# The first eight heads' scores from plain fp32 products with the other head's rows zeroed

**Trace summary.** How to read it: one execution, slowest core, us unless ns; L and a number is a source line. 1 busy time by engine, 2 the same in 40 slices (tenths; PEclk the granted TensorE clock), 3 DMA queues, 4 the chain that set the end, 5 groups by cost and what they waited for, 6 DMA issues and landing times.

```text
span 98.9 us, 1876 instructions; the slowest of 8 cores (95.8 to 98.9 us)
## 1 busy us (share of the span) xinstructions
PE 85.0 (86%) x682; PEld 64.3 (65%) x682; DVE 53.4 (54%) x117; ACT 44.1 (45%) x75; POOL 55.1 (56%) x74
## 2 busy tenths in 40 slices
PE   0009996999799799999979989999999999999990
PEld 0006863765466577555447657566998999999980
DVE  4143370395984700689598464677877734042521
ACT  5002118504440373745365383897747662445100
POOL 7820205996688036859479383478087768553100
PEclk9999999999965557999999999999999999999999
DMA  1799736599944990031300795000000000000032
GB/s 53 91 173 325 170 113 216 165 389 290 343 172 143 258 263 31 0 109 34 82 0 3 142 125 64 0 0 7 0 0 0 0 0 7 0 0 0 7 137 69
DMA packets 7416, 9.84 MB, mean 99 GB/s; under 512 B 720, under 2 KB 5552, under 8 KB 7408
## 3 DMA queue, kind: packets, MB, share of 16 engines
q1 hardware_dynamic: 7408, 9.73, 36.8%
HBM read 4.98 MB, written 0.52 MB: 56 GB/s over the span
## 4 chain that ended last, share of the span: by engine, by line
PE 67%; DMA 11%; ACT 6%; DVE 5%; issue 3%; POOL 2%; SPq 2%; DVEq 0%; ACTq 0%
PE banks L823 9%; PE banks L797 7%; PE banks L883 5%; DMA QKS<-QK 5%; PE banks L837 5%; PE banks L788 4%; PE banks L854 4%; PE banks L874 4%; PE banks L790 4%; PE banks L789 4%; PE banks L918 4%; PE banks L917 4%; PE banks L916 4%; DMA X<-x 4%; PE banks L858 4%
## 5 line engine op out<-in xcount | busy, mean ns | idle before, releaser
L734 DVE TENSOR_REDUCE M<-banks 128x2 f32<-128x288 f32 (+1 forms) x32 | 16.5, 567 | 9.0 <-PE banks L858 8.9
L643 ACT ACTIVATE P<-banks 128x800 f32<-128x800 f32 x16 | 12.9, 834 | 10.8 <-PE banks L874 10.7
L573 POOL TENSOR_SCALAR_AFFINE_SELECT P<-P 128x224 f32<-128x224 f32 (+1 forms) x32 | 12.2, 409 | 8.7 <-ACT P L643 8.7
L478 POOL TENSOR_TENSOR IN<-GU,IN 128x512 fp32r<-128x512 f32 x7 | 9.1, 1302 | 9.4 <-ACT IN L595 9.4
L823 PE MATMUL banks<-TAPS,ROWS 32*128 32x384 f32 (+2 forms) x40 | 10.0, 597 | 0.4 <-DVE QK L679 0.4
L781 PE MATMUL banks<-ID,Z 128*128 128x128 f32 x16 | 3.3, 331 | 7.5 <-DVE Z L726 7.5
L837 PE MATMUL banks<-ZT,WQK 128*128 128x256 f32 x32 | 8.4, 416 | 0.9 <-ACT ZT L595 0.9
L916 PE MATMUL banks<-Y,WGUh 128*128 128x256 f32 x32 | 9.2, 288 | 0.0
L788 PE MATMUL banks<-WD,IN 128*128 128x256 f32 x32 | 9.1, 286 | 0.0
L764 DVE TENSOR_TENSOR GU<-GU,banks 128x512 f32<-128x512 f32 x8 | 5.4, 683 | 6.9 <-PE banks L918 5.6
L790 PE MATMUL banks<-WD,IN 128*128 128x256 f32 x32 | 9.0, 282 | 0.0
(11 more groups left out here) (68 smaller groups left out, 183.1 us busy)
## 6 DMA issues: line engine op xcount, KB each, us to landing
QKS<-QK SPq DMA_DIRECT2D x12, 256.0 KB, 3.9
OVERD<-over_down SPq DMA_DIRECT2D x2, 512.0 KB, 6.0
WP<-W SPq DMA_DIRECT2D x8, 128.0 KB, 4.3
TAPS<-points SPq DMA_DIRECT2D x1, 640.0 KB, 5.6
X<-x SPq DMA_DIRECT2D x4, 128.0 KB, 4.6
WQK<-wqk SPq DMA_DIRECT2D x2, 256.0 KB, 6.5
out<-X SPq DMA_DIRECT2D x4, 128.0 KB, 1.8
TAPS<-points SPq DMA_DIRECT2D x1, 384.0 KB, 8.0
```

What stands on the lines that cost most here:

```text
L643: nc.scalar.activation(P[:, g % 2, 2 * (n % 2):2 * (n % 2) + 2, :], pair(what, t, n)[:, :, 0:SW], ACT.Exp, scale=SCALE).then_inc(exp_done, 1)
L734: i = nc.vector.tensor_reduce(out=M[:, t, n // HP, it, :, n % HP], in_=pair(what, t, n)[:, :, cols], axis=AX.X, op=ALU.max, negate=True)
```

**Old kernel.**

| what | us |
|---|---|
| median of 3 runs | 101.67 (99.71 to 103.2) |
| the profiled execution's own time | 100.64 |
| its span, slowest core (core 5) | 98.9 |
| spans of the other cores | 95.8 to 97.6 |
| TensorE busy on core 5 | 85.0 (86%) |
| VectorE, ScalarE, GpSimd busy | 53.4, 44.1, 55.1 |
| mean granted TensorE clock, core 5; other cores | 0.948; 0.982 to 0.999 |
| DMA | 9.84 MB in 7416 packets |

**Task.**

```python
def attn(x, wq, wk, wv, wo):          # b 16, s 256, d 256
    q, k, v = ((x @ w.T).reshape(b, s, 16, 16) for w in (wq, wk, wv))
    scores = jnp.einsum('bihd,bjhd->bhij', q, k) * 16 ** -0.5
    scores = jnp.where(idx[None, :] - idx[:, None] > 16, -jnp.inf, scores)
    out = jnp.einsum('bhij,bjhd->bihd', jax.nn.softmax(scores, axis=-1), v)
    return out.reshape(b, s, d) @ wo.T

def ffn(x, gate_cp, up_cp, down_cp):  # inner width 1024
    gate_w, up_w, down_w = (spline_reconstruct(cp) for cp in (gate_cp, up_cp, down_cp))
    return (silu(x @ gate_w.T) * (x @ up_w.T)) @ down_w.T

x = x + attn(layernorm(x), wq, wk, wv, wo)
x = x + ffn(layernorm(x), gate_cp, up_cp, down_cp)
```

**Patch.** For turn 0, heads 0 to 7 (the first half, tokens `scores1.0.0` to `.3` and `scores2.0.0` to `.3`), q and k are projected with weight columns in another order (`by_group`): each group of 32 partitions holds two heads on alternate rows. ScalarE writes the projection to `QD` scaled by a 0/1 column, VectorE writes it again with the other column, so that each copy has one head's rows and zeros for the other. The score products are fp32 over 32 rows of `QD`. No high and low parts are made for this half, and its three `qk_rows` transfers are gone. Maxima go from `MTD` with a plane of ones into the zero rows of `QD`. The order lists are new on every engine; `x.0.1` is issued ahead of `ident`, five of the six `heat` tokens and the `pace` tokens are gone, and `wqk` has a third block of 256 KB.

```diff
+        def direct(t, n):
+            return t == 0 and n < HP
+        def rows_of_group(n, a):
+            r = 64 * a + 32 * (n % 2)
+            return slice(r, r + 32)
...
     # sync, maxima
+                    if direct(t, n * HP):
+                        sp.wait_ge(ones_filled, 1)
+                        for e in range(2):
+                            sp.dma_start(QD[1 - e:128:32, e, :, :], MTD[HP * e:HP * e + HP, :, :]).then_inc(m_loaded[t][n], DMA)
...
     # scalar, qk
-                    if t:
+                    if direct(t, n * HP):
+                        act.wait_ge(ident_loaded, DMA)
+                        nc.scalar.activation(QD[:, 0, :, :], halves(bank(what, t, n)), ACT.Copy, scale=ID[:, 128:129]).then_inc(qk_high, 1)
+                        continue
+                    if t and n:
...
     # vector, qk
+                    if direct(t, n * HP):
+                        ts(QD[:, 1, :, :], halves(bank(what, t, n)), ID[:, 129:130], None, ALU.mult).then_inc(qk_low, 1)
+                        continue
...
     # tensor, qk
-                    pe.wait_ge(wqk_loaded[n], DMA)
+                    m = 2 if direct(t, n * HP) else n
+                    pe.wait_ge(wqk_loaded[m], DMA)
...
     # tensor, scores1 (scores2 alike, with k and q exchanged)
-                    pe.wait_ge(qk_loaded[t][n // HP], N_QK)
+                    if direct(t, n):
+                        pe.wait_ge(*((qk_low if n // 2 else qk_high), 1))
+                    else:
+                        pe.wait_ge(qk_loaded[t][n // HP], N_QK)
...
-                            mm(pr[:, a, c:c + w], QKS[r, t, n, 0, it * 128:(it + 1) * 128], QKS[r, t, n, 1, 0:w],
+                            q, k = QKS[r, t, n, 0, :], QKS[r, t, n, 1, :]
+                            if direct(t, n):
+                                q, k = (QD[rows_of_group(n, a), n // 2, side, :] for side in range(2))
+                            mm(pr[:, a, c:c + w], q[:, it * 128:(it + 1) * 128], k[:, 0:w],
                                start=it == 1, stop=False, skip_group_check=True)
...
     # gpsimd, fill
-                    nc.gpsimd.memset(QKS[:, t, :, n, :].bitcast(F32), value).then_inc(cleared, 1)
+                    nc.gpsimd.memset(QKS[:, t, 0 if t else HP:NP, n, :].bitcast(F32), value).then_inc(cleared, 1)
...
     # the start of TensorE's order
-        turn1.0.0 heat.0.0 qk.0.0 qk.0.1 pieces.0.0 jumps.0.0 turn1.1.0 qk.1.0 scores1.0.0 qk.1.1 scores1.0.1 heat.0.1
-        scores1.0.2 jumps.0.1 scores1.0.3 pieces.0.1 scores1.0.4 maxima.0.0 scores1.0.5 scores1.0.6 heat.0.2 jumps.0.2
-        pieces.0.2 scores1.0.7 scores2.0.0 scores2.0.1 scores2.0.2 v.0.0 scores2.0.3 scores1.1.0 maxima.0.1 jumps.0.3
+        turn1.0.0 heat.0.0 qk.0.0 qk.0.1 turn1.1.0 scores1.0.0 qk.1.0 jumps.0.0 scores1.0.1 pieces.0.0 scores1.0.2
+        jumps.0.1 scores1.0.3 pieces.0.1 scores1.0.4 scores1.0.5 maxima.0.0 qk.1.1 scores1.0.6 scores1.0.7 jumps.0.2
+        pieces.0.2 scores2.0.0 scores2.0.1 maxima.0.1 v.0.0 scores2.0.2 jumps.0.3 scores1.1.0 scores1.1.1 pieces.0.3
```

More of the change, by code:

```diff
@@ L215, in spline_tables @@
         rows.reshape(128, -1), powers.reshape(128, INTER), over, over_down, turned.reshape(128, -1))]
-PARTS = {"heat": 60, "pace": 4, "turn1": 1, "qk": 2, "v": 1, "scores1": 8, "maxima": 2, "scores2": 8, "select": 8, "av": NG, "heads": 2, "heads_high": 2,
+PARTS = {"heat": 60, "turn1": 1, "qk": 2, "v": 1, "scores1": 8, "maxima": 2, "scores2": 8, "select": 8, "av": NG, "heads": 2, "heads_high": 2,
          "wo": 1, "turn2": 1, "moments": 2, "gate": 4, "up": 4, "inner_high": 4, "down": 4, "y": 2, "stats1": 1, "norm1": 1, "stats2": 1, "norm2": 1,
@@ L237 @@
     "sync": """
[L238 to L241, removed]
+        x.0.0 x.0.1 x.1.0 ident.0.0 wqk.0.2 mask.0.0 points.0.0 x.1.1 wqk.0.1 over.0.0 wqk.0.0 rows.0.0 points.0.1
+        qk_rows.0.1 over.0.1 over_down.0.1 wo.0.0 maxima.0.0 wv.0.0 qk_rows.1.0 over_down.0.0 maxima.0.1 qk_rows.1.1
@@ L242 @@
+        turned.0.0 permute.0.0 permute.0.1 maxima.1.0 permute.0.2 maxima.1.1 permute.0.3 y.0.0 y.0.1 y.1.0 y.1.1""",
     "gpsimd": """
-        fill.0.0 fill.0.1 stats1.0.0 stats1.1.0 pieces.0.0 fill.1.0 fill.1.1 pieces.0.1 pieces.0.2 pieces_low.0.0
-        pieces_low.0.1 pieces.0.3 select.0.0 pieces_low.0.2 select.0.1 pieces_low.0.3 pieces_low.0.4 pieces.0.6
-        select.0.2 select.0.3 pieces_low.0.5 select.0.4 select.0.5 pieces.0.7 select.0.6 select.0.7 select.1.0
+        fill.0.0 stats1.0.0 stats1.1.0 fill.0.1 fill.1.0 pieces.0.0 pieces.0.1 pieces.0.2 fill.1.1 pieces_low.0.0
@@ L246 @@
+        pieces_low.0.1 pieces.0.3 select.0.0 pieces_low.0.2 pieces_low.0.3 pieces_low.0.4 select.0.1 select.0.2
+        pieces.0.6 select.0.3 pieces.0.7 select.0.4 pieces_low.0.5 select.0.5 select.0.6 select.0.7 select.1.0
         select.1.1 select.1.2 select.1.3 stats2.0.0 select.1.4 select.1.5 select.1.6 select.1.7 down_low.0.0
-        inner_low.0.0 down_low.0.1 stats2.1.0 inner_low.0.1 down_low.0.2 inner_low.0.2 inner_low.0.3 down_low.0.3
+        down_low.0.1 inner_low.0.0 stats2.1.0 inner_low.0.1 down_low.0.2 down_low.0.3 inner_low.0.2 inner_low.0.3
@@ L248 @@
         inner_low.1.0 inner_low.1.1 inner_low.1.2""",
     "scalar": """
[L250 to L257, removed]
-    "vector": """
[L259 to L265, removed]
@@ L266 @@
-    "tensor": """
-        turn1.0.0 heat.0.0 qk.0.0 qk.0.1 pieces.0.0 jumps.0.0 turn1.1.0 qk.1.0 scores1.0.0 qk.1.1 scores1.0.1 heat.0.1
-        scores1.0.2 jumps.0.1 scores1.0.3 pieces.0.1 scores1.0.4 maxima.0.0 scores1.0.5 scores1.0.6 heat.0.2 jumps.0.2
-        pieces.0.2 scores1.0.7 scores2.0.0 scores2.0.1 scores2.0.2 v.0.0 scores2.0.3 scores1.1.0 maxima.0.1 jumps.0.3
[L270 to L276, removed]
+        turn1.0.0 qk.0.0 turn1.1.0 qk.0.1 qk.1.0 spline_out.0.0 spline_out.0.1 spline_out.0.2 spline_out.0.3
@@ new lines @@
+        maxima.0.0 qk.1.1 pieces.0.0 pieces.0.1 pieces.0.2 scores2.0.0 pieces.0.3 pieces.0.4 maxima.0.1 v.0.0
+        scores2.0.1 pieces.0.5 scores2.0.2 spline_out.0.6 spline_out.0.7 scores2.0.3 turned_high.0.0 scores2.0.4
+        scores2.0.5 scores2.0.6 maxima.1.0 scores2.0.7 scores2.1.0 v.1.0 maxima.1.1 scores2.1.1 scores2.1.2
+        scores2.1.3 scores2.1.4 scores2.1.5 turn2.0.0 scores2.1.6 scores2.1.7 down_high.0.0 moments.0.0 moments.0.1
+        down_high.0.1 gate.0.0 inner_high.0.0 gate.0.1 down_high.0.2 inner_high.0.1 gate.0.2 down_high.0.3 turn2.1.0
@@ new lines @@
+        gate.0.3 moments.1.0 moments.1.1 inner_high.0.2 inner_high.0.3 gate.1.0 inner_high.1.0 gate.1.1 gate.1.2
+        inner_high.1.1 gate.1.3 inner_high.1.2 inner_high.1.3""",
+    "vector": """
+        stats1.0.0 fill.0.0 norm1.0.0 stats1.1.0 qk.0.0 norm1.1.0 taps.0.0 qk.0.1 qk.1.0 scores1.0.0 taps.0.1
+        scores1.0.1 scores1.0.2 scores1.0.3 scores1.0.4 scores1.0.5 qk.1.1 scores1.0.6 scores1.0.7 pieces.0.4
+        pieces.0.5 scores1.1.0 scores1.1.1 scores1.1.2 av.0.0 scores1.1.3 scores1.1.4 scores1.1.5 av.0.1 scores1.1.6
+        pieces.0.8 pieces.0.9 heads.0.0 av.0.2 scores1.1.7 av.0.3 heads.0.1 wo.0.0 stats2.0.0 norm2.0.0 av.1.0 av.1.1
+        turn2.0.0 heads.1.0 av.1.2 moments.0.0 av.1.3 heads.1.1 up.0.0 moments.0.1 wo.1.0 stats2.1.0 up.0.1 norm2.1.0
+        up.0.2 turn2.1.0 moments.1.0 moments.1.1 up.0.3 up.1.0 up.1.1 y.0.0 up.1.2 up.1.3 y.0.1 inner_low.1.3 y.1.0
+        y.1.1""",
@@ new lines @@
+    "tensor": """
+        turn1.0.0 heat.0.0 qk.0.0 qk.0.1 turn1.1.0 scores1.0.0 qk.1.0 jumps.0.0 scores1.0.1 pieces.0.0 scores1.0.2
+        jumps.0.1 scores1.0.3 pieces.0.1 scores1.0.4 scores1.0.5 maxima.0.0 qk.1.1 scores1.0.6 scores1.0.7 jumps.0.2
+        pieces.0.2 scores2.0.0 scores2.0.1 maxima.0.1 v.0.0 scores2.0.2 jumps.0.3 scores1.1.0 scores1.1.1 pieces.0.3
+        scores1.1.2 scores2.0.3 av.0.0 scores1.1.3 scores1.1.4 scores1.1.5 av.0.1 scores2.0.4 scores1.1.6 jumps.0.4
+        scores2.0.5 scores2.0.6 pieces.0.4 scores1.1.7 scores2.0.7 maxima.1.0 av.0.2 v.1.0 av.0.3 scores2.1.0
+        maxima.1.1 scores2.1.1 scores2.1.2 wo.0.0 scores2.1.3 scores2.1.4 av.1.0 scores2.1.5 av.1.1 turn2.0.0
+        scores2.1.6 scores2.1.7 av.1.2 moments.0.0 av.1.3 moments.0.1 up.0.0 gate.0.0 wo.1.0 up.0.1 gate.0.1 up.0.2
+        gate.0.2 up.0.3 turn2.1.0 gate.0.3 down.0.0 moments.1.0 moments.1.1 down.0.1 gate.1.0 up.1.0 gate.1.1 gate.1.2
+        down.0.2 up.1.1 gate.1.3 up.1.2 up.1.3 down.0.3 down.1.0 down.1.1 down.1.2 down.1.3""",
@@ L342, in per_turn @@
             return [sb(f"{name}{t}", shape, dt) for t in range(TURNS)]
-        ID = sb("ID", [128, 128])
+        ID = sb("ID", [128, 130])
         MASK = sb("MASK", [128, 2, 128], BF16)
         HEAT = sb("HEAT", [128, S], BF16)
-        WQK = sb("WQK", [128, 2, KB, D])
+        WQK = sb("WQK", [128, 3, KB, D])
         WV = sb("WV", [128, KB, D])
@@ L362, in build @@
         QK = sb("QK", [128, 2, 4, S], F32R)
+        QD = sb("QD", [128, 2, 2, S])
         V = sb("V", [128, TURNS, TT, H, 2, DH])
@@ L368, in build @@
```

(49 more changed lines are left out.)

**Estimate beforehand.** Past its first product TensorE was taken to bound the kernel. The terms +3.2 - 1.6 - 0.4 - 1.8 - 0.5 gave about -1.1 us, so 100.6 us, range 98.3 to 103.0.

**After the run.** Slower: a run takes 2.4% more time than it did.

| | before | after |
|---|---|---|
| median of 5 runs each, us | 100.94 (99.71 to 103.2) | 102.53 (102.5 to 103.48) |
| ratio, 95% interval | | 1.0238 (1.0144 to 1.0332) |
| span of the slowest core, us | 98.9 | 100.8 |
| TensorE busy, that core, us | 85.0 | 85.8 |
| spans of the cores, median, us | 97.05 | 98.25 |

The changed kernel is slower by 2.4%; the interval leaves open whether by more than 2%. By the medians of all runs the change cost 1.6%: the kernel before scatters more (99.71 to 103.2 us) than the changed one (102.5 to 103.48).

The account below looks back on a forecast made before the run.

Parts of the forecast that it names:

- The products: TensorE, first half's scores: eight tokens of plain fp32 products at 0.7 to 0.95 us each add 2 to 4 us, say 3.2.
- The feared case: Score products on TensorE: two heads' products do not overlap, a token takes about 1.35 us, time ends near 104.5 us.
- The fillers and the start: TensorE: dropping five fillers of three products returns 1.6 us; issuing the second x block one issue earlier returns 0.4 us.
- The gaps: TensorE: waits around the projections and later waits on maxima and spline chunks shrink, taken as 1.8 us back.
- The clock: Lower clock level, 0.50, through 29 to 35 us on the slowest core: denser early work may shorten it, 0.5 us back.

**Why the prediction was wrong.**

The forecast was a change of about 1.1 us to the better, to 100.6 us, with 19% for slower by over 2%. The kernel became slower by 2.4% (ratio 1.0238, 1.0144 to 1.0332); 102.53 us lies inside the range of 98.3 to 103.0, but on the other side of the kernel before.

**The main cause.** GpSimd's constant fills of the stacked tile (2.69 us) were moved beside VectorE's normalisation of the second turn. VectorE stood still until they were done: one block took 2.75 us instead of 0.41. On six of eight cores of the profiled run TensorE waited 1.01 to 1.66 us for it. On the slowest core, which had also waited 1.06 us for the second weight block, the clock then fell to a mean of 0.72 over 18 to 24 us, where one projection took 3.54 instead of 1.99 us; the other five kept their clock, so the fall there is not shown to come from the fills alone. In all five runs the core that set the time was one with a mean clock of 0.965 to 0.983. With the fills moved ahead of the first norm and nothing else touched, the kernel took 100.92 us, 0.9993 of the kernel before (0.9901 to 1.0084). The reverse holds too: the kernel before with two such fills placed beside that normalisation rose from 100.36 to 104.51 us. The delay itself is about 1 us of span: cores at a clock of 0.995 or more had a median of 98.25 us in the changed kernel and 97.2 with the fills first, on another chip. The rest goes with the clock, which was below that in 16 of 40 core records of the changed kernel and in 11 of 56 with the fills first.

**The products: right in kind, low in size.** The forecast added 2 to 4 us, taking 3.2, for eight tokens of fp32 products. The trace has 0.88 us instead of 0.38 us a token on the chain, 4.0 us in all, and with the direct products in the order lists of the kernel before, the cores at full clock became 3.55 us longer (95.7 to 99.25). This is the largest single cost of the change, but the rest of it pays it back: with the fills moved ahead and all fp32 products in place the ratio is 0.9993. The feared case, no overlap of the two heads and 1.35 us a token, did not come. At the pace of the projections (four fp32 products of 256 columns in 1.95 us) the 800 columns of a token would take an estimated 1.5 us one behind the other; they took 0.88. The Trainium skill, "TensorE: Matmul & The Clock Gate", section "Part 3: Packing small matmuls — row/col tiling", says that products in different row groups of the array run at the same time; the 0.88 us agree.

**The fillers and the start.** The fifteen removed products on constants were counted at 1.6 us; no run tested them alone. The earlier start, from issuing the second block of `x` sooner, was counted at 0.4 us; the first transposes began at a median of 6.43 us over the cores instead of 7.35, so it was 0.9.

**The gaps: the step that failed.** The forecast took 1.8 us back from gaps of TensorE near the start, since scores no longer wait for stacked rows. The gap of 0.87 us before the third projection did go, but new ones came: 1.01 to 1.66 us for the second turn's normalised rows on six cores, and 0.46 and 1.06 us for the second weight block on two, which is now issued behind a larger table. On the slowest cores all waits of TensorE behind its first transposes rose from 3.5 to 6.0 us, where the forecast had the gaps fall by 1.8. Two of its readings were off as well. It counted about 1 us of gap inside the first two projections; sixteen instructions in 4.49 us against 1.99 for eight leave 0.5. And it let the scores begin right behind the projections, near 12 us: they began at 16.66 us on the slowest core, since TensorE's new list has the second turn's transposes in front of them, and these waited for the held-up normalisation. I had read which waits would vanish, and not what each engine's new list puts next to what.

**The clock: half right.** The forecast allowed 0.5 us for a shorter stretch at the lower clock. With the direct products in the order lists of the kernel before, 1.5 us came back this way: 46 of 56 core records were at 0.995 or more, against 14 of 40 of the kernel before. In the changed kernel 24 of 40 had it, but never the core that set the time.

**What to carry to other kernels.**

When a diff reorders the lists, lay the neighbouring engine's list beside it and ask of each moved instruction what it now runs next to: constant fills on GpSimd that cost nothing in one place held up VectorE by 2.3 us in another. Price work on TensorE at equal clocks, core by core, before adding terms: 3.55 us of products showed as 1.2% of the time because more cores kept the full clock. A gap costs more than its own length where the clock falls behind it.

**What the runs showed of the hardware.**

- Cheaper products made the kernel much slower. With the eight tokens' products over 32 rows in one pass (0.45 us a token instead of 0.95) the times were 104.94 to 116.55 us, and the clock stood at 0.50 from 45 to 58 us although TensorE was busy for 12.91 of those 13 us. A full busy row does not say which clock was granted: read the two side by side. Why the clock fell with these products is open.
- VectorE's `tensor_scalar` from SBUF to SBUF was held up by a GpSimd fill (2.75 us instead of 0.41), the same operation with PSUM as its source was not: on core 6 of the changed kernel's profile it began at 13.29 us, inside a fill from 13.04 to 15.73 us, and took 0.75 us, as with no fill beside it; the normalisation behind it took 2.24 us for two blocks.
